# Attention with group norm on 8 cores: where images of x are kept, how many value tiles are held, and the order of tasks and norms

## What was changed

Three images of x (0 to 2) get places of their own in `x_kept`; the fourth is held in `x_apart` (first half) and in the place of image 0 (second half). Image 1 is normalised into the place of image 2, before that is loaded, image 2 into `x_apart`, one tile after the other, and image 3 in place, in halves. Residuals of images 0 to 2 are added to the kept x and stored from there; only image 3 is loaded again. The value ring has four places for seven. From image 1 on, value products 2 and 3 of an image stand in steps 0 and 1 of the next, the next image's first mixing products in steps 4 and 5, the second half's in steps 1 and 2. The next image's scale and high part come in step 2 for 4 (for image 2, tile 1: step 3), the group statistics in step 1 for 2. The special order at the end of an image (`ends_image`) is gone.

```diff
-MEAN_STEP = 2
+STATS_STEP = 0
+SCALE_STEP = 2
...
-VALUE_RING = 7
...
-        x_sb = sb("x_sb", [P, CT, N])
+        x_kept = sb("x_kept", [P, B - 1, CT, N])
+        x_apart = sb("x_apart", [P, CT, BANK])
+        x_sb = x_kept[:, 0]
...
-        val_hi = sb("val_hi", [P, VALUE_RING, 2, C], F32R)
-        val_lo = sb("val_lo", [P, VALUE_RING, 2, C], F32R)
+        val_hi = sb("val_hi", [P, QB, 2, C], F32R)
+        val_lo = sb("val_lo", [P, QB, 2, C], F32R)
...
-        y = sb("y", [P, HALVES, CT, BANK])
...
+        def x_part(c, t, half):
+            if c < B - 1:
+                return x_kept[:, c, t, half * BANK:(half + 1) * BANK]
+            return x_apart[:, t] if half == 0 else x_kept[:, 0, t, 0:BANK]
+        def norm_pieces(c, t):
+            if c == 1:
+                return [(slice(0, N), x_kept[:, 1, t], x_kept[:, 2, t])]
+            if c == 2:
+                return [(slice(0, N), x_kept[:, 2, t], x_apart[:].rearrange("p t n -> p (t n)"))]
+            return [(slice(half * BANK, (half + 1) * BANK), x_part(c, t, half), x_part(c, t, half))
+                    for half in range(HALVES)]
+        def tiles_done(c, t):
+            return CT * c + (t + 1) * (HALVES if c == B - 1 else 1)
+        def y_at(half, t):
+            c, part = divmod(half, HALVES)
+            if c < B - 1:
+                return x_part(c, t, part)
+            return x_kept[:, 0, t, BANK:N] if part == 0 else x_kept[:, 0, t, 0:BANK]
...
-            if g >= BLOCKS:
+            b, i = divmod(g, KB)
+            if b == 0:
+                second_half = [("mix", 0, t, 1) for t in range(CT)]
+                values = [("val", 0, quarter) for quarter in range(QB)]
+                next_first_half = [("mix", 1, t, 0) for t in range(CT)]
+                return [[*second_half, *values[:-1], *next_first_half, values[-1]][i]]
+            if b == B:
+                return [("val", B - 1, QB - 1)] if i == 0 else []
+            if b > B:
                 return []
-            b, i = divmod(g, KB)
-            second_half = [("mix", b, t, 1) for t in range(CT)]
-            values = [("val", b, quarter) for quarter in range(QB)]
+            behind = [("val", b - 1, 2), ("val", b - 1, 3)] if b > 1 else []
+            ahead = [("mix", b + 1, 0, 0), ("mix", b + 1, 1, 0), ("val", b, 0), ("val", b, 1)]
             if b + 1 == B:
-                product = [*second_half, None, None, *values][i]
-                return [product] if product else []
-            next_first_half = [("mix", b + 1, t, 0) for t in range(CT)]
-            product = [*second_half, *values, *next_first_half][i]
-            if b == 0:
-                product = [*second_half, *values[:-1], *next_first_half, values[-1]][i]
-            return [product]
-        def ends_image(g, steps):
-            return g < BLOCKS - KB and g % KB >= KB - steps
-        def high_step(b, t):
-            return norm_step(b) + 2 + (t if b == 0 else 0)
-        def norm_step(b):
-            return MEAN_STEP if b else 0
+                ahead = [None, ("val", b, 0), ("val", b, 1), ("val", b, 2)]
+            product = [behind[0:1], behind[1:2] + [("mix", b, 0, 1)], [("mix", b, 1, 1)], [], *([task] for task in ahead)][i]
+            return [task for task in product if task]
...
         def scale_step(b, t):
-            return norm_step(b) + 2 if b else 1 + t
+            return SCALE_STEP + (t if b == 1 else 0) if b else 1 + t
...
-            return (QB * b + quarter) % VALUE_RING
+            return quarter
...
+        THIRD_IMAGE = {5: (0, 0), 6: (0, 1), 7: (1, 0), 8: (1, 1)}
+        FOURTH_IMAGE = {13: (0, 0), 14: (0, 1), 15: (1, 0), 16: (1, 1)}
+        LAST_AGAIN = {22: (0, 0), 23: (0, 1), 26: (1, 0), 27: (1, 1)}
...
+            def load_part(c, t, half):
+                if c == 2:
+                    sp.wait_ge(h_ready, tiles_done(1, t))
+                if c == 3 and half == 0:
+                    sp.wait_ge(h_ready, tiles_done(2, CT - 1))
+                if c == 3 and half == 1:
+                    sp.wait_ge(stored[0][t], DMA_INC)
+                sp.dma_start(x_part(c, t, half), x_half[c, half, :, t]).then_inc(x_loaded[c][t][half], DMA_INC)
+            def load_again(part, t):
+                if part == 0:
+                    sp.wait_ge(stored[1][t], DMA_INC)
+                else:
+                    sp.wait_ge(h_ready, tiles_done(3, t))
+                sp.dma_start(y_at(HALVES * (B - 1) + part, t), x_half[B - 1, part, :, t]
+                             ).then_inc(again_loaded[part][t], DMA_INC)
...
+                quarter, phase = divmod(g, QB)
+                half = quarter - PV_LAG // QB - 1
+                if phase < CT and half >= 0 and not late:
+                    store(half, phase)
+                if late and g in THIRD_IMAGE:
+                    load_part(2, *THIRD_IMAGE[g])
+                if late and g in FOURTH_IMAGE:
+                    load_part(3, *FOURTH_IMAGE[g])
+                if late and g in LAST_AGAIN:
+                    load_again(*LAST_AGAIN[g])
...
-                act.wait_ge(normed, CT * (c - 1) + t + 1)
-                nc.scalar.copy(h_hi[:, c % 2, t], x_of(c)[:, t]).then_inc(h_hi_ready, 1)
+                act.wait_ge(normed, tiles_done(c, t) - CT)
+                for cols, _, place in norm_pieces(c, t):
+                    nc.scalar.copy(h_hi[:, c % 2, t, cols], place).then_inc(h_hi_ready, 1)
...
-                nc.vector.tensor_scalar(x_of(c)[:, t], x_of(c)[:, t], gain[:, t:t + 1], shift[:, t:t + 1],
-                                        ALU.mult, ALU.add).then_inc(normed, 1)
+                if c == 2 and t > 0:
+                    dve.wait_ge(h_ready, tiles_done(c, t - 1))
+                for _, piece, place in norm_pieces(c, t):
+                    nc.vector.tensor_scalar(place, piece, gain[:, t:t + 1], shift[:, t:t + 1],
+                                            ALU.mult, ALU.add).then_inc(normed, 1)
...
-                dve.wait_ge(h_hi_ready, CT * c + t + 1)
-                nc.vector.tensor_tensor(h_lo[:, c % 2, t], x_of(c)[:, t], h_hi[:, c % 2, t].bitcast(F32),
+                dve.wait_ge(h_hi_ready, tiles_done(c, t))
+                for cols, _, place in norm_pieces(c, t):
+                    nc.vector.tensor_tensor(h_lo[:, c % 2, t, cols], place, h_hi[:, c % 2, t, cols].bitcast(F32),
                                         ALU.subtract).then_inc(h_ready, 1)
...
-                if b > 0 and b + 1 < B and i == norm_step(b):
+                if b > 0 and b + 1 < B and i == STATS_STEP + CT - 1:
                     group_stats(b + 1)
...
+                    if half >= HALVES * (B - 1):
+                        dve.wait_ge(again_loaded[half % HALVES][t], DMA_INC)
+                    nc.vector.scalar_tensor_tensor(y_at(half, t), out_banks(half)[:, t],
+                                                   out_b[:, t:t + 1], y_at(half, t),
                                                    ALU.add, ALU.add).then_inc(y_ready, 1)
...
-                if ends_image(g, 1):
-                    drain_tasks(g)
...
-                if ends_image(g, 2):
-                    invert_sum(g)
...
+                    if b > 0 and STATS_STEP <= i < STATS_STEP + CT:
+                        channel_stats(b + 1, i - STATS_STEP)
                     if i == scale_step(b, 0):
                         group_scale(b + 1)
-                    if b > 0 and i == scale_step(b, 0):
-                        for t in range(CT):
+                    for t in range(CT):
+                        if b > 0 and i == scale_step(b, t):
                             scale(b + 1, t)
...
-                if not ends_image(g, 1):
-                    drain_tasks(g)
+                drain_tasks(g)
...
                     if b > 0:
-                        pe.wait_ge(h_ready, CT * (b + 1))
+                        pe.wait_ge(h_ready, tiles_done(b, CT - 1))
```

More of the change, by code:

```diff
@@ L118, in attention_block @@
         row_inv = sb("row_inv", [P, 2])
-        x_second = y[:].rearrange("p h t n -> p (h t n)").rearrange("p (t n) -> p t n", t=CT)
-        def x_of(c):
-            return x_second if c == 1 else x_sb
+        def x_part(c, t, half):
[16 more added lines that the diff above has]
+            return x_kept[:, 0, t, BANK:N] if part == 0 else x_kept[:, 0, t, 0:BANK]
         ps_scores = ps("ps_scores", [P, 2, N])
@@ L136, in attention_block @@
         first_loaded = [sem(f"first_loaded_{t}") for t in range(CT)]
-        x_loaded = {c: [sem(f"x_loaded_{c}_{t}") for t in range(CT)] for c in range(1, B)}
+        x_loaded = {c: [[sem(f"x_loaded_{c}_{t}_{h}") for h in range(HALVES)] for t in range(CT)] for c in range(1, B)}
         qk_loaded = sem("qk_loaded")
@@ L207, in tasks_of @@
         def tasks_of(g):
-            if g >= BLOCKS:
+            b, i = divmod(g, KB)
[7 more added lines that the diff above has]
+            if b > B:
                 return []
-            b, i = divmod(g, KB)
```

(79 more changed lines are left out.)

## What the kernel has to compute

```python
h = group_norm(x, norm_w, norm_b)                     # 8 groups of 32 channels
qkv = jnp.einsum('oc,bchw->bohw', qkv_w, h)
q, k, v = jnp.split(qkv, 3, axis=1)                   # q, v: (b, n, c); k: (b, c, n)
attn = jnp.einsum('bnc,bcm->bnm', q, k) * C ** (-0.5)
attn = jax.nn.softmax(attn, axis=-1)
out = jnp.einsum('bnm,bmc->bnc', attn, v)
proj = jnp.einsum('oc,bchw->bohw', proj_w, out) + proj_b
return x + proj
```

## The kernel as it stood

| what | value |
|---|---|
| time, median of 3 | 241.68 us |
| the profiled execution: its time, its span | 241.8 us, 240.2 us |
| spans of the 8 cores | 236.8 to 240.2 us |
| granted TensorE clock, mean of each core | 0.993 to 1.0 |
| busy PE, DVE, ACT, POOL | 231.4, 173.9, 133.3, 18.0 us |
| DMA | 30.65 MB |
| chain that ended last | PE 94%, DMA 3%, DVE 1%, issue 1% |

### Profiler output for the unedited kernel

One profiled execution on the slowest core, in us unless ns is written; L12 is line 12 of the kernel. 1 busy time (PEld: TensorE's weight loads), 2 busy tenths in 40 slices (PEclk: granted clock), 3 DMA queues, 4 the chain that ended last, 5 costly groups with the idle time before them and its releaser, 6 DMA issues.

```text
span 240.2 us, 3777 instructions; the slowest of 8 cores (236.8 to 240.2 us)
## 1 busy us (share of the span) xinstructions
PE 231.4 (96%) x1128; PEld 195.4 (81%) x1128; DVE 173.9 (72%) x266; ACT 133.3 (55%) x180; POOL 18.0 (7%) x17
## 2 busy tenths in 40 slices
PE   5599999999999999999999999999999999999995
PEld 5567889888888888888888888888888888888894
DVE  1588888888877885989777975989556955976411
ACT  2073688998545626685456626584565566653100
POOL 0020025654000000000000000000000000000000
PEclk9999999999999999999999999999999999999999
DMA  4930037855464433387654324274655446456441
GB/s 100 294 132 3 0 89 190 245 129 114 113 174 91 87 84 93 84 224 217 179 157 105 74 62 130 50 212 91 169 133 129 94 106 182 126 113 179 138 166 44
DMA packets 25571, 30.65 MB, mean 128 GB/s; under 512 B 2896, under 2 KB 20560, under 8 KB 25552
## 3 DMA queue, kind: packets, MB, share of 16 engines
q1 hardware_dynamic: 25408, 30.42, 48.1%
q10 hardware_dynamic: 144, 0.00, 0.0%
HBM read 9.44 MB, written 4.19 MB: 57 GB/s over the span
## 4 chain that ended last, share of the span: by engine, by line
PE 94%; DMA 3%; DVE 1%; issue 1%; POOL 0%; DVEq 0%; POOLq 0%
PE ps_scores L768 14%; PE ps_scores L769 14%; PE ps_scores L770 14%; PE ps_out L768 10%; PE ps_out L769 10%; PE ps_out L770 10%; PE ps_task L768 6%; PE ps_task L769 6%; PE ps_task L770 6%; DMA x_sb<-x 3%; PE ps_task L883 1%; PE ps_out L878 1%; PE ps_task L784 1%; PE ps_scores L887 0%; DVE h_lo L567 0%
## 5 line engine op out<-in xcount | busy, mean ns | idle before, releaser
L457 ACT ACTIVATE probs<-ps_scores,neg_max 128x1024 f32<-128x1024 f32 x32 | 35.8, 1117 | 41.9 <-DVE neg_max L639 41.4
L639 DVE TENSOR_REDUCE neg_max<-ps_scores 128x1 f32<-128x1024 f32 x32 | 39.0, 1220 | 24.3 <-PE ps_scores L770 24.3
L467 ACT ACTIVATE probs<-probs,row_inv 128x1024 f32<-128x1024 f32 x32 | 37.0, 1156 | 26.9 <-DVE row_inv L644 26.9
L768 PE MATMUL ps_scores<-h_hi,mix_hi 128*128 128x512 f32 x128 | 49.9, 390 | 0.1
L769 PE MATMUL ps_scores<-h_lo,mix_hi 128*128 128x512 f32 x128 | 49.9, 390 | 0.0
L770 PE MATMUL ps_scores<-h_hi,mix_lo 128*128 128x512 f32 x128 | 49.8, 389 | 0.0
L769 PE MATMUL ps_out<-pT_lo,val_hi 128*128 128x512 f32 (+1 forms) x112 | 42.9, 383 | 0.0
L768 PE MATMUL ps_out<-pT_hi,val_hi 128*128 128x512 f32 (+1 forms) x112 | 42.8, 382 | 0.0
L770 PE MATMUL ps_out<-pT_hi,val_lo 128*128 128x512 f32 (+1 forms) x112 | 42.7, 381 | 0.0
L662 DVE STREAM_TRANSPOSE flipped<-probs 128x1024 f32<-128x1024 f32 x32 | 39.5, 1236 | 0.4 <-ACT probs L467 0.4
L423 ACT CAST pT_hi<-moved 128x1024 fp32r<-128x1024 f32 x32 | 33.0, 1036 | 5.0 <-DMA moved<-flipped 3.8
(11 more groups left out here) (93 smaller groups left out, 273.5 us busy)
## 6 DMA issues: line engine op xcount, KB each, us to landing
moved<-flipped SPq DMA_DIRECT2D x128, 128.0 KB, 2.7
y<-x SPq DMA_DIRECT2D x16, 256.0 KB, 3.1
out<-y SPq DMA_DIRECT2D x15, 256.0 KB, 3.0
x_sb<-x SPq DMA_DIRECT2D x6, 512.0 KB, 4.7
y<-x SPq DMA_DIRECT2D x2, 512.0 KB, 11.7
flipped<-qkv_w SPq DMA_DIRECT2D x1, 512.0 KB, 10.2
moved<-projT_w SPq DMA_DIRECT2D x1, 256.0 KB, 11.9
flipped<-qkv_w SPq DMA_DIRECT2D x1, 256.0 KB, 11.6
```

The lines of the kernel that those rows point to most:

```text
L457: nc.scalar.activation(probs[:, s].rearrange("p (d j a) -> p d j a", d=QUARTERS, a=Q), by_quarter, ACT.Exp, bias=neg_max[:, s:s + 1], accu ...
L467: nc.scalar.mul(probs[:, s], probs[:, s], row_inv[:, s:s + 1]).then_inc(scaled, 1)
L639: nc.vector.tensor_reduce(neg_max[:, g % 2:g % 2 + 1], ps_scores[:, g % 2], AX_X, ALU.max, negate=True).then_inc(max_ready, 1)
L768: nc.tensor.matmul(dst, w_hi, m_hi, start=start, stop=False)
```

## On the chip

Change in run time: +6.3%.

The changed kernel takes 256.65 us (median of 8 runs, 256.54 to 257.41) against 241.65 us before in the same comparison (8 runs, 240.84 to 242.15): a ratio of 1.0632, interval 1.0612 to 1.0653. It is 15.0 us slower; 249.6 us and at most 252.5 us had been forecast. The profiled execution took 256.55 us, with a span of 255.0 us on its slowest core.

A forecast was written before the change was run, and what follows sets the result against it. The prediction took TensorE to bound the kernel and added two new waits to the time before: 241.7 + 5.3 + 2.9 = 249.9 us. It stated 249.6 us, range 245.5 to 252.5 us.

The forecast's parts named there:

- TensorE bounds the kernel, and fewer loads bring nothing: Whole kernel: TensorE issues without a gap once started, so removing about 3 MB of repeated loads shortens nothing on the path.
- Image 2: TensorE waits 5.3 us for the split of tile 1: Image 2, step 4: first mixing product is due at 83.9 us, second tile's split ends about 89.2 us; 5.3 us wait.
- Image 3: the residual comes late and costs 2.9 us: Image 3: split ahead of the residual makes it end near 143.0 us, needed at about 140.1 us; 2.9 us more.
- The sum of the waits is the cost: Whole kernel: TensorE's two waits, 5.3 and 2.9 us, are added at their own length to 241.7 us, giving 249.9 us.
- The way to the other side: Rival: idle VectorE and ScalarE pull both splits ahead, TensorE never waits, time stays 241.7 us; within 0.3% given 0.06.

## Afterwards

### Why the prediction was right in direction and too small

The main cause is the order of work. An image takes eight steps, and in these the norm of the next image and its first mixing products were moved two steps up. So on VectorE the norm's split (the subtraction that makes the low part h_lo), with the wait for ScalarE's copy ahead of it, now stands one step before the residual of step 4 (the addition of x, which empties the banks that TensorE writes next), and in image 2 tile 1 goes a step behind tile 0. TensorE, which before waited for nothing in mid-stream, now stands still three times, for 6.91, 0.66 and 3.15 us, and runs at half clock behind the waits, which costs another 4.3 us: 15.0 us together, and 15.0 us were measured. With the norm and the first mixing products back in their old steps, image 2 normalised in place (which leaves its raw x out of the residual) and all the rest kept, the kernel took 242.55 us, against 241.2 for the kernel before on that chip; with the new order alone, put on the kernel before, 250.64 us.

- *TensorE bounds the kernel, and fewer loads bring nothing.* Right. The memory traffic fell from 30.65 to 27.51 MB, and the variant with the kept images and the old norm timing, at 242.55 us against 241.2, gained nothing by it.
- *Image 2: TensorE waits 5.3 us for the split of tile 1.* The mechanism was right, the term too small: 6.91 us. The end of the split had been put at about 89.2 us, with no rows for its parts, and came at 87.1. The step that failed is the arrival of TensorE, which was read off where the value task of the same step stood before, 83.9 us. TensorE came at 80.35 us. In the new order two tasks instead of four lie between the image's start and that step, and the two value products that are gone from there took 1.41 us each (one fills 83.92 to 85.33 us in the kernel before); the other 0.8 us is a stream that began sooner on the profiled core, whose waits at the start come to 4.8 us in place of 5.9. No matmul is saved by the new order, for the two tasks come later: an earlier arrival only makes the wait longer. The two errors, 2.1 us in the split and 3.55 us in the arrival, partly cancel. Normalising both tiles at once took this wait away and 3.4 us of the loss (11.6 us over the kernel before in place of 15.0), and laid bare a wait of 3.16 us for the residual behind it.
- *Image 3: the residual comes late and costs 2.9 us.* Right in kind: 3.15 us for the residual, and 0.66 us for the split ahead of it, which had been left out. The split ended at 144.1 us; TensorE had come for it at 143.55 us. The two waits come to 3.8 us, so the term was 0.9 us too small, and that 3.15 alone lies so near 2.9 is luck. The forecast did not count that step 3 of this image has no value product now: that spares VectorE a low part of 0.67 us ahead of the residual, but brings TensorE there one product of 1.41 us sooner, counted from the scores of step 2; by estimate that makes 0.7 of the 0.9 us.
- *The sum of the waits is the cost.* This is the step that failed most. The forecast priced a wait of TensorE at its own length. Before, the granted clock was 1.0 all through; in the changed kernel it was 0.50, the level of 1.2 GHz, for about the first 3.0 us of matmuls behind the first wait and for about 6.1 us behind the wait for the residual, which cost 1.4 and 2.9 us. Kept busy through the waits by matmuls whose results are thrown away, TensorE kept a clock of 1.00 and the kernel lost 11.4 us in place of 15.0 (ratio 1.0473, interval 1.0432 to 1.0514). The Trainium skill, page "TensorE: Matmul & The Clock Gate", Part 1, "What's actually happening", describes the throttled state as the default that activity releases; the trace agrees, with 0.54 granted in the stretch of 4.26 us without a matmul. The same page of the Trainium skill, section "Wait — 56ns, not 53.3ns?", has matmuls of 512 columns starting 426.7 ns apart at the low level and 215.7 ns at the high one: the first agrees with 0.43 us here, the second is shorter than the 0.2275 us that these matmuls take, and the measurement decides.
- *The way to the other side: VectorE and ScalarE pull both splits ahead.* It did not happen. VectorE was idle 2.64 and 3.23 us right before the two splits of image 2, but at the head of an ordered list, so nothing behind could use the time.

The predicted waits, 8.2 us, with the measured clock loss of 4.3 us would have given 254.2 us; the rest is 2.5 us of waits undercounted. The forecast itself, 249.6 us, lay 0.3 us under its own sum, 241.7 + 5.3 + 2.9 = 249.9 us.

### What to carry to other kernels

When work is moved earlier on a helper engine, look at what now stands behind it in that engine's list: here a residual that had been free became a wait of 3 us. When tasks are moved between steps, count anew when the bounding engine arrives; a task taken from ahead of a wait makes the wait longer and saves nothing. And price a wait of TensorE above its length: here 10.7 us of waits cost 15.0 us.

### What the runs showed of the hardware

The clock was low behind short waits too: in the kernel before with the new order alone, TensorE waited 2.65 us at each of two images, and 0.50 was granted in stretches behind both. Behind the waits of 0.66 us (the changed kernel) and 0.58 us (the norm's timing put back) the matmuls went on 0.23 to 0.24 us apart after the first.

It need not fall during the wait. With the new order alone the granted clock was 1.00 through the first wait (84.3 to 86.9 us). TensorE took up work at 87.06 us, its next matmuls started at 87.37 and 87.62 us, and only from there were they 0.43 us apart, at 0.50.

How long the clock stayed low differed between waits of one run. In the changed kernel matmuls were slow for about 3.0 us behind 6.91 us of waiting, and for 6.1 us behind 3.15 us. With the new order alone two waits of the same 2.65 us had 3.4 and 6.1 us of slow matmuls behind them. So the time lost by the clock does not go with the length of the wait: 1.4 us behind the longest one, 2.9 us behind the one of 3.15 us, and 1.6 and 2.9 us behind two equal ones. What decides between them stays open.
